# Gate magnitudes of 24 units written in place by ScalarE, signed gates kept in DRAM and reloaded

## What was changed

During the second half of the up products the finished signed gates of chunks 1 to 6 are stored to a new DRAM tensor, three units at a time. Then ScalarE overwrites two of each three units in `G` by their magnitude, each behind the sigmoid of the gate five further on. In the peak stage these 24 units are read where they lie; the other 24 have their magnitude made in the buffers `AB`, by ScalarE and VectorE in turn. In the down stage the signed gates of chunks 1 to 6 are loaded back into `G`, one chunk at a time. Some loops of ScalarE, VectorE and SyncE are unrolled.

```diff
@@ -60,6 +60,7 @@
     h_dram = nc.dram_tensor("h_scratch", (CHUNKS, P, TPC, D), F32, kind="Internal").ap()
     g_dram = nc.dram_tensor("gate_scratch", (UNITS, P, PAIR), F32, kind="Internal").ap()
     u_dram = nc.dram_tensor("up_scratch", (UNITS, P, PAIR), F32, kind="Internal").ap()
+    s_dram = nc.dram_tensor("signed_gate", (CHUNKS, P, UPC, PAIR), I16, kind="Internal").ap()
     wg_dram = nc.dram_tensor("w_gate_parts", (OT, P, 2, D), F16, kind="Internal").ap()
     wu_dram = nc.dram_tensor("w_up_parts", (OT, P, 2, D), F16, kind="Internal").ap()
     wd_dram = nc.dram_tensor("w_down_parts", (KD, 3, P, 2, D), F16, kind="Internal").ap()
...
@@ -835,35 +839,47 @@
                 i, k = divmod(n, UPC)
                 return G[:, peak_chunk(i) * UPC + k, :]
 
+            def free_buffer(s):
+                if s >= 3:
+                    dve.wait_ge(p_peaked, at(STAGED[s - 3]))
+
             def negated_gate(n):
 
-                if n > 0:
-                    dve.wait_ge(ga2_ready, at(n // 2 - 1))
+                i = DVE_MADE.index(n)
+                if i > 0:
+                    dve.wait_ge(ga2_ready, at(i - 1))
                 nc.vector.tensor_scalar(NG, gate_of(n), -1.0, None, ALU.mult).then_inc(ng_ready, 1)
 
             def gate_magnitude(n):
 
-                dve.wait_ge(ng_ready, at(n // 2))
-                nc.vector.tensor_tensor(AB[:, n % 3, :], gate_of(n), NG, ALU.max).then_inc(ga2_ready, 1)
-
-            dve.sem_inc(ng_ready, 1)
-            dve.sem_inc(ga2_ready, 1)
+                dve.wait_ge(ng_ready, at(DVE_MADE.index(n)))
+                free_buffer(STAGED.index(n))
+                nc.vector.tensor_tensor(AB[:, STAGED.index(n) % 3, :], gate_of(n), NG, ALU.max).then_inc(ga2_ready, 1)
+
+            def magnitude_of(n):
+
+                if n not in STAGED:
+                    q = peak_chunk(n // UPC) * UPC + n % UPC
+                    dve.wait_ge(gm_ready, at(KEPT.index(q)))
+                    return G[:, q, :]
+                if n == STAGED[0]:
+                    dve.wait_ge(ga_first, 1)
+                elif n in DVE_MADE:
+                    dve.wait_ge(ga2_ready, at(DVE_MADE.index(n)))
+                else:
+                    dve.wait_ge(ga_ready, at(ACT_MADE.index(n)))
+                return AB[:, STAGED.index(n) % 3, :]
+
             for n in range(UNITS):
                 if n > 1:
                     dve.wait_ge(p_peaked, at(n - 2))
-                if n % 2 == 0:
-                    if n + 2 < UNITS:
-                        negated_gate(n + 2)
-                    if n == 0:
-                        dve.wait_ge(ga_first, 1)
-                    else:
-                        dve.wait_ge(ga2_ready, at(n // 2))
-                else:
-                    if n + 1 < UNITS:
-                        gate_magnitude(n + 1)
-                    dve.wait_ge(ga_ready, at(n // 2))
+                if n + 2 in DVE_MADE:
+                    negated_gate(n + 2)
+                if n + 1 in DVE_MADE:
+                    gate_magnitude(n + 1)
+                magnitude = magnitude_of(n)
                 dve.wait_ge(ua_ready, at(n))
-                nc.vector.tensor_tensor_reduce(PJ[:, n % 2, :], AB[:, n % 3, :], UA[:, n % 3, :], 1.0, 0.0,
+                nc.vector.tensor_tensor_reduce(PJ[:, n % 2, :], magnitude, UA[:, n % 3, :], 1.0, 0.0,
                                                op0=ALU.mult, op1=ALU.max,
                                                accum_out=p_acc[:, n:n + 1]).then_inc(p_peaked, 1)
             step(nc.vector.tensor_tensor(tmp[:, 0:1], s_gg, s_u, ALU.mult))
...
@@ -883,7 +899,9 @@
                 nc.vector.tensor_tensor(OL[:, par, 0, :], OI[:, 0, 0:CHUNK], OH[:, par, 0, :],
                                         ALU.subtract).then_inc(half_ready, 1)
 
-            def product_units(c, par, ups=None):
+            def product_units(c, par, ups=None, reloaded=False):
+                if reloaded:
+                    dve.wait_ge(ld_sg[(c - 1) % 2], ((c - 1) // 2 + 1) * 16)
                 for k in range(UPC):
                     q, s = c * UPC + k, k % 2
                     up = UI[:, s, :] if ups is None else ups[:, k]
...
@@ -922,10 +940,10 @@
             product_units(0, 0, U0)
             step(nc.vector.tensor_scalar(c_out, s_p, w_undo, None, ALU.mult))
             step(nc.vector.tensor_scalar(c_out, c_out, gates[:, 1:2], None, ALU.mult))
-            with dve.Fori(0, CHUNKS // 2 - 1) as j:
-                product_units(j * 2 + 1, 1)
+            for j in range(CHUNKS // 2 - 1):
+                product_units(j * 2 + 1, 1, reloaded=True)
                 output_tiles(j, 0)
-                product_units(j * 2 + 2, 0)
+                product_units(j * 2 + 2, 0, reloaded=True)
                 output_tiles(j, 1)
             product_units(CHUNKS - 1, 1)
             output_tiles(CHUNKS // 2 - 1, 0)
...
@@ -1144,8 +1162,12 @@
                         act.wait_ge(sq_ready, at(UNITS - 1))
                     act.wait_ge(sq2_ready, at(q - 3))
                     nc.scalar.activation(GB[:, k % 3, :], G[:, q, :], ACT.Sigmoid, scale=s_g).then_inc(sig2_ready, 1)
-
-            with act.Fori(0, CHUNKS // 2 - 1) as c:
+                    if q - KEPT_LAG in KEPT:
+                        kept = q - KEPT_LAG
+                        act.wait_ge(st_sg[(kept // 3 - 2) % 3], ((kept // 3 - 2) // 3 + 1) * 16)
+                        nc.scalar.activation(G[:, kept, :], G[:, kept, :], ACT.Abs).then_inc(gm_ready, 1)
+
+            for c in range(CHUNKS // 2 - 1):
                 second_half(c)
             second_half(CHUNKS // 2 - 1, late=True)
 
...
@@ -1164,11 +1186,11 @@
                                      scale=c_u).then_inc(ua_ready, 1)
                 if n == 0:
                     act.wait_ge(gg_ready, at(UNITS - 1))
-                elif n % 2 == 0:
-                    q = peak_chunk(i) * UPC + k + 1
-                    if n > 1:
-                        act.wait_ge(p_peaked, at(n - 2))
-                    nc.scalar.activation(AB[:, (k + 1) % 3, :], G[:, q, :], ACT.Abs).then_inc(ga_ready, 1)
+                elif n + 1 in ACT_MADE:
+                    s = STAGED.index(n + 1)
+                    q = peak_chunk((n + 1) // UPC) * UPC + (n + 1) % UPC
+                    act.wait_ge(p_peaked, at(STAGED[s - 3]))
+                    nc.scalar.activation(AB[:, s % 3, :], G[:, q, :], ACT.Abs).then_inc(ga_ready, 1)
 
 
             for k in range(UPC):
...
@@ -1687,9 +1709,24 @@
             with sp.Fori(0, CHUNKS // 2 - 1) as c:
                 first_half(c, range(12))
             first_half(CHUNKS // 2 - 1, range(8))
-            with sp.Fori(CHUNKS // 2, CHUNKS - 1) as c:
+            def signed_out(u):
+
+                for h in range(UPC // 3, (CHUNKS - 1) * UPC // 3):
+                    if (3 * h + 2) // 2 == u:
+                        c, part = h // 2, slice(h % 2 * 3, h % 2 * 3 + 3)
+                        sp.wait_ge(gg_ready, at(3 * h + 2))
+                        if h >= 5:
+                            sp.wait_ge(gm_ready, at(KEPT.index(3 * h - 9)))
+                        sp.dma_start(s_dram[c][:, part], G[:, 3 * h:3 * h + 3, :]).then_inc(st_sg[(h - 2) % 3], 16)
+
+            def signed_back(c):
+
+                sp.dma_start(G[:, c * UPC:(c + 1) * UPC, :], s_dram[c]).then_inc(ld_sg[(c - 1) % 2], 16)
+
+            for c in range(CHUNKS // 2, CHUNKS - 1):
                 for k in range(UPC):
                     store(c + CHUNKS, k, u_dram, c * UPC + k)
+                    signed_out((c - CHUNKS // 2) * UPC + k)
 
             for s in range(3):
                 sp.wait_ge(st_stg[s], (UNITS // 3 + 5) * 16)
...
@@ -1702,6 +1739,7 @@
             for k in range(UPC):
                 sp.wait_ge(stg_ready, at((2 * CHUNKS - 1) * OT + 2 * k + 1))
                 sp.dma_start(u_dram[UNITS - UPC + k], LU[:, k, :]).then_inc(st_lu, 16)
+                signed_out(UNITS // 2 - UPC + k)
             sp.wait_ge(sq2_ready, at(UNITS - 1))
             for k in range(3):
                 load_up(UPC + k, k)
...
@@ -1739,10 +1777,15 @@
                     sp.wait_ge(st_out[par], (j + 2) * 16)
                     sp.dma_start(HB[:, par], h_dram[j * 2 + par + 2]).then_inc(ld_hb[par], 16)
 
-            with sp.Fori(0, CHUNKS // 2 - 1) as j:
+            sp.wait_ge(p_peaked, at(UNITS - 1))
+            signed_back(1)
+            for j in range(CHUNKS // 2 - 1):
                 up_units(j * 2 + 1)
+                signed_back(j * 2 + 2)
                 out_chunk(j, 0, True)
                 up_units(j * 2 + 2)
+                if j * 2 + 3 < CHUNKS - 1:
+                    signed_back(j * 2 + 3)
                 out_chunk(j, 1, True)
             up_units(CHUNKS - 1)
             out_chunk(CHUNKS // 2 - 1, 0, False)
...
@@ -1820,7 +1863,13 @@
     return {0: CHUNKS - 1, CHUNKS - 1: 0}.get(i, i)
 
 
-ACT_EVENTS = {"w_summed", "dev_ready", "squared", "whi_ready", "ghi_ready", "xn_ready", "xnh_ready", "exp_ready", "prh_ready", "stg_ready",
```

(10 more changed lines are left out.)

## The program it belongs to

```python
def act_qdq(x):
    qmax = 2.0 ** (ACT_BITS - 1) - 1.0
    scale = jnp.maximum(jnp.max(jnp.abs(x)) / qmax, 1e-12)
    return jnp.clip(jnp.round(x / scale), -qmax - 1.0, qmax) * scale
...
x = act_qdq(x)
up = act_qdq(x @ lpbq_dequant(w_up).T)
gate = act_qdq(x @ lpbq_dequant(w_gate).T)
sig = fixed_qdq_u16(jax.nn.sigmoid(gate))
gate = act_qdq(gate * sig)
o = act_qdq(gate * up)
return o @ lpbq_dequant(w_down).T
```

## The kernel as it stood

| | |
|---|---|
| time, median of 3 runs | 1122.78 us (1122.42 to 1125.06) |
| the profiled execution | 1128.42 us, span 1126.6 us |
| TensorE busy | 1014.0 us, 90% |
| VectorE busy | 867.3 us, 77% |
| ScalarE busy | 602.9 us, 54% |
| TensorE's last matmul of the up products ends | 781.6 us from the start |
| first peak operation on VectorE (L866) starts | 789.42 us from the start |
| ScalarE's longest wait in the peak stage | 5.13 us, up to 810.85, for `up_scratch` |
| store of one unit (512 KB), issue to landing | 3.7 us |
| load of one unit (512 KB), issue to landing | 5.0 us |
| down stage, busy in 900 to 930 us | TensorE 30.00, VectorE 14.83, ScalarE 6.91 us |

### Profiler output for the unedited kernel

How to read it: one execution, slowest core, us unless ns; L and a number is a source line. 1 busy time by engine, 2 the same in 40 slices (tenths; PEclk the granted TensorE clock), 3 DMA queues, 4 the chain that set the end, 5 groups by cost and what they waited for, 6 DMA issues and landing times.

```text
span 1126.6 us, 15707 instructions
## 1 busy us (share of the span) xinstructions
PE 1014.0 (90%) x4979; PEld 500.4 (44%) x4979; DVE 867.3 (77%) x1413; ACT 602.9 (54%) x993; POOL 140.5 (12%) x132
## 2 busy tenths in 40 slices
PE   3999899998999999999999999997002999999998
PEld 2555566564744444444444444443000444444443
DVE  6997887745778899877688899999899944455551
ACT  4667776655323233233899996766899222121220
POOL 1356566562000000000000000000000000000000
PEclk9999999999999999999999999999556999999999
DMA  9966977657476556678988862243995555444440
GB/s 281 316 121 152 219 186 161 154 138 174 152 206 195 155 171 189 192 251 238 258 292 305 293 228 112 104 156 124 248 370 190 187 187 187 156 167 158 144 157 37
DMA packets 197602, 217.26 MB, mean 193 GB/s; under 512 B 141234, under 2 KB 150706, under 8 KB 195378
## 3 DMA queue, kind: packets, MB, share of 16 engines
q1 hardware_dynamic: 196736, 216.57, 63.6%
q10 hardware_dynamic: 818, 0.13, 0.1%
HBM read 106.56 MB, written 76.55 MB: 163 GB/s over the span
## 4 chain that ended last, share of the span: by engine, by line
PE 82%; issue 9%; DVE 4%; DMA 2%; ACT 2%; POOL 1%; SPq 0%; ACTq 0%; POOLq 0%; DVEq 0%
PE bank L1318 42%; PE bank L1392 19%; PE bank L1236 6%; PE bank L1265 5%; PE bank L1411 3%; PE bank L1253 2%; PE bank L1251 2%; PE bank L1333 1%; DMA arena<-arena 1%; POOL arena L1448 1%; ACT arena L1007 1%; DMA arena<-in_L_xattn_rms_scale 1%; PE bank L1206 0%; PE bank L1248 0%; PE bank L1221 0%
## 5 line engine op out<-in xcount | busy, mean ns | idle before, releaser
L1318 PE MATMUL bank<-arena 128*128 (+1 forms) x2232 | 481.9, 379 | 0.0
L1318 PEld LDWEIGHTS bank<-arena 128*128 128x128 f16 x2232 | 218.4, 98 | 263.1
L1392 PE MATMUL bank<-arena 128*128 128x512 f16 x1008 | 217.7, 379 | 0.0
L1117 ACT ACTIVATE arena<-bank,arena 128x512 f32<-128x512 f32 x180 | 125.1, 706 | 149.1 <-PE bank L1318 110.2
L1392 PEld LDWEIGHTS bank<-arena 128*128 128x128 f16 x1008 | 98.6, 98 | 118.9
L1182 ACT ACTIVATE arena<-arena 128x1024 int16<-128x1024 f32 x42 | 48.3, 1151 | 161.6 <-DMA arena<-up_scratch 134.6
L902 DVE SCALAR_TENSOR_TENSOR arena<-arena 128x1024 int16<-128x1024 int16 x47 | 60.1, 1280 | 74.9 <-ACT arena L1182 74.6
L1236 PE MATMUL bank<-arena 128*128 128x512 f16 x384 | 89.3, 384 | 3.9 <-DVE arena L537 2.8
L1201 PE MATMUL bank<-arena 128*128 128x512 f16 (+1 forms) x67 | 17.5, 416 | 82.6 <-DVE arena L866 82.6
L1265 PE MATMUL bank<-arena 128*128 128x512 f16 x384 | 89.3, 384 | 2.5 <-DMA arena<-arena 2.5
L1432 POOL PARTITION_ALL_REDUCE arena<-arena x6 | 3.6, 596 | 602.5 <-DVE arena L748 258.3
(11 more groups left out here) (206 smaller groups left out, 1289.4 us busy)
## 6 DMA issues: line engine op xcount, KB each, us to landing
arena<-up_scratch SPq DMA_DIRECT2D x84, 512.0 KB, 5.0
gate_scratch<-arena SPq DMA_DIRECT2D x48, 512.0 KB, 3.8
arena<-gate_scratch SPq DMA_DIRECT2D x48, 512.0 KB, 5.0
up_scratch<-arena SPq DMA_DIRECT2D x48, 512.0 KB, 3.7
h_scratch<-arena SPq DMA_DIRECT2D x8, 1024.0 KB, 5.1
arena<-h_scratch SPq DMA_DIRECT2D x8, 1024.0 KB, 4.9
arena<-in_x SPq DMA_DIRECT2D x7, 1024.0 KB, 10.6
out<-arena SPq DMA_DIRECT2D x7, 1024.0 KB, 4.4
```

Of the source, the lines that this page charges most:

```text
L1117: nc.scalar.activation(STG[:, k % 3, o % 2, :], banks[o % MM][:, :], ACT.Copy, scale=(u_undo if up else g_undo)[:, o:o + 1]).then_inc(stg_ ...
L1318: last = nc.tensor.matmul(banks[o % MM][:, :], W[:, W_AT[o], a, k, :], XT[:, cx, x_part, k, :], start=i == 0, stop=i == 3 * KD - 1)
L1392: last = nc.tensor.matmul(banks[par * TPC + tt][:, :], part[:, par, o, tt * P:(tt + 1) * P], WD[:, o // KD, :, a, o % KD, :], start=i == 0 ...
```

## Timing with the edit

New time over old: 1.005, so close to no change.

The change made the kernel slower: 1129.99 us (median of 6 runs, 1126.51 to 1131.52) against 1122.47 us (6 runs, 1122.28 to 1125.06) for the kernel before. The ratio is 1.005, with a 95% interval of 1.0031 to 1.0069, so 3.5 to 7.7 us more; the medians are 7.5 us apart, at the upper end of that. The recorded execution took 1130.28 us, with a span of 1128.5 us, and is one of the six; the one of the kernel before, with 1128.42 us, lies above all of its timed ones.

A forecast was written before the change was run, and what follows sets the result against it. VectorE was taken to bound the peak stage, VectorE and TensorE the second half of the up products, TensorE the down stage. 1122.8 us, less 9 gained in the peak stage, plus 17 lost in the up products: about 1131; predicted 1130, range 1114 to 1140.

The forecast's parts named there:

- the mechanism: Up products, second half: ScalarE stands before an Abs until its gates are stored, so sigmoids come late to VectorE.
- both main terms: The 17 us lost in the up products and the 9 us gained in the peak stage.
- That VectorE has no slack in the second half of the up products: Second half of up products: VectorE and TensorE show no gap, while ScalarE is busy 20.4 of 30 us.
- The size of the loss: Up products: six gates take about 17 us against VectorE's 14; 18 us lost in six rounds, 13 if stores take 3.5.
- The gain in the peak stage: Peak stage, bounded by VectorE: twelve of 23 magnitudes at 0.95 us go, 11.4 us, of which 9 us kept.
- the wait for up values: Peak stage: the wait for the thirteenth unit's up values at 810 stays; some 2 us of gain fall before it.
- DMA in the peak stage: Peak stage: next units at 1.30 us each ask for about 400 GB/s, where 393 was reached with DMA engines full.
- The down stage: Down stage: TensorE sets the pace, 30.0 of 30 us at 900 to 930, so six reloads and unrolled loops cost nothing.
- The strongest way to the other side: Up products: VectorE never waits, as stores land soon enough or sigmoids run ahead; 1114 us; chance of faster 0.28.

## Looking back

### Why the prediction was right, and which terms were off

The forecast was slower, 1130 us, as the balance of a loss in the up products and a gain in the peak stage. 1129.99 us was measured, 3.5 to 7.7 us above the kernel before. The direction and the mechanism hold; both main terms were somewhat too large, and the closeness of the two medians is partly luck. The balance was put at 8 us; the two stages by themselves give 12.3 - 8.0 = 4.3 us, the ratio of the timed executions 5.6, and their medians 7.5.

**The main cause.** In the kernel with the change ScalarE writes the magnitude of a gate only after the signed gate has been stored, and it stands in its own order until then: 18.9 us in six waits in the trace of the change. The sigmoids behind it come late, and VectorE, which bounds the second half of the up products together with TensorE, waits 11.5 us for them. The up products took 496.9 us instead of 484.6. With only the position of these operations (Abs) moved, from five gates behind the sigmoid to seven, all 24 Abs and all stores and reloads still in place, the wait for stores fell to 1.2 us, the up products took 484.6 us again, and the kernel took 1117.19 us, 0.7% less than before the change (interval 0.42 to 0.97%).

**That VectorE has no slack in the second half of the up products.** This step held. Between 710 and 740 us it was busy 30.00 of 30 us before the change and 25.99 with it; TensorE was busy 30.00 both times, since the lost time came out as a longer tail: TensorE's last up product ended at the same point, and VectorE's last reduction 12.0 us later (796.1 against 784.1).

**The size of the loss.** The forecast followed one loop from a finished gate through its store, the Abs and the next sigmoids, got about 17 us for six gates, and 18 us lost in six rounds, of which the sum took 17, or 13 us if a store took 3.5 us. A round took 16.35 us, where VectorE by itself takes 14.2 (two gates in 4.72 us), and the loss was 12.3 us. The term that was mis-sized is the store: estimated at 4.4 us from the 3.7 us of a 512 KB store, it landed with 768 KB after 3.3 us in the median, and after 4.2 us at most. The 3.7 us were the median of 48 stores over the whole of the up products. Those that the kernel before issued from 680 to 750 us, in the stage that the change touches, landed sooner:

```profile
L1624 SPq DMA_DIRECT2D up_scratch<-arena x14: 340/340/348, 682.0 to 746.2; - x14
...
DMA to landing us min/median/max: 2.6/2.6/2.7
```

From 2.6 us, and the 409 GB/s of the peak stage for the other 256 KB, an estimate for 768 KB is 3.2 us. So the trace of the kernel before held the right size, in the rows of the stage itself. The Trainium skill, page "DMA: Bandwidth & Descriptors", section "Anatomy of one DMA — SWDGE (gpsimd) path", gives a fixed part of about 2 us and 436 GB/s for the rest, stated for the GpSimd path, while these stores go by SyncE's queue; by that an estimate for 768 KB is 3.8 us, and the measured 3.3 us lies a little under it.

**The gain in the peak stage.** The forecast took 11.4 us for twelve magnitudes that VectorE no longer makes, took off some 2 us for the wait for up values, and kept 9. By the traces the stage went from 78.8 to 70.8 us, 8.0 us less, and a kernel with the shorter peak stage alone was 6.4 us faster than the kernel before (4.3 to 8.4). The wait was mis-sized. The loads of the up values of the third chunk in line are issued behind twelve loads of down weights (18.95 us of issue), and the operation that needs them starts 22.8 us after the first peak operation, where it was 22.7 before. By the program's order three of the twelve dropped magnitudes lie ahead of that operation, 3 x 0.95 = 2.9 us, and the wait takes them back: VectorE, which arrives earlier, waits 6.1 us where it waited 3.2, and a second wait is 0.7 us (at 830.85) where it was 0.3. So its waits grew from 3.6 to 6.8 us, and 11.4 - 3.2 = 8.2 us, beside 8.0 measured. That the two agree so closely says little, as two recordings of the kernel before differ by 1.2 us in this stage. That the queue of loads sets the time is read from the traces; no kernel with another order was run.

**DMA in the peak stage.** The forecast doubted that 1.30 us for a unit could be fed, with 393 GB/s seen before. It could: six units took 7.81 us at 409 GB/s, with DMA full.

**The down stage.** The forecast had the six reloads and the unrolled loops cost nothing. The rest of the down stage behind its first chunk took 221.2 or 221.3 us in each kernel, with and without them.

**The strongest way to the other side** was that the store lands soon enough for VectorE not to wait, with 1114 us. That did not happen at the distance that the change has; two gates more of distance bring it about but for 1.2 us of ScalarE's waits, with 1117.19 us, or 4.7 to 10.9 us less than the kernel before.

### What to carry to other kernels

An operation that must wait for a store or a load should not stand in the order of an engine whose next results a saturated engine needs; the free time of that engine (ScalarE was idle for a third) says nothing about it. Follow the loop once round with the durations of the trace, from the result that is stored to the operation behind the wait and on to what the bound engine needs next: if it is longer than that engine's own time for the same work, move the waiting operation later, here by two gates (one was not tried), at no cost in work. Take the time of a store or a load from the stage where the new one will stand, not from the median of the whole kernel: here 2.6 us instead of 3.7. When a stage is made faster, look at which waits in it end at a fixed time, because they give part of the gain back.

### What the runs showed beside that

TensorE's clock fell back between the filler matmuls and the first down product in some executions and not in others. The fillers are 22 matmuls near the end of the peak stage whose results nobody reads; they keep TensorE running. In the first recording of the kernel before they had reached full clock at 868, ended early, left 2.4 us of idle time, and the clock fell to half (0.50, 1.2 GHz) as the down products began:

```profile
868.00:870.00 2.00, 2.00 (x11) 0.89 (x10) 1.77 (x6) 2.00 (x3) 0.10 (x1) 1.00 0.00 0
870.00:872.00 2.00, 0.45 (x3) 0.00 (x0) 1.50 (x5) 2.00 (x3) 0.25 (x1) 1.00 0.00 0
872.00:874.00 2.00, 1.16 (x6) 0.51 (x6) 1.87 (x5) 1.84 (x2) 0.00 (x0) 0.96 0.00 0
874.00:876.00 2.00, 2.00 (x6) 0.76 (x5) 1.93 (x4) 0.00 (x0) 0.00 (x0) 0.50 0.48 115
```

In the trace of the change the clock rose later, the fillers took 7.74 us instead of 6.32, only 1.0 us of idle time was left, and the clock stayed at full level:

```profile
872.00:874.00 2.00, 2.00 (x8) 0.74 (x7) 1.41 (x5) 2.00 (x3) 0.35 (x1) 0.64 0.00 0
874.00:876.00 2.00, 1.40 (x7) 0.44 (x5) 1.79 (x7) 2.00 (x3) 0.00 (x0) 1.00 0.00 0
876.00:878.00 2.00, 1.62 (x8) 0.79 (x9) 1.93 (x5) 1.36 (x2) 0.00 (x0) 1.00 0.00 0
```

The first down chunk took 32.6 us in the two recorded executions with 2.4 and 2.5 us of idle time (this one, and that of the kernel with the magnitudes written two gates later), and 30.8 to 30.9 us in the other four, which had 1.0 to 1.6 us. It is worth 1.7 to 1.8 us, and it came with and without the change, so it is no part of the result. That the idle time makes the clock fall was not tried by itself. The Trainium skill, page "TensorE: Matmul & The Clock Gate", section "Part 1: The HAM clock gate (the "warmup" mystery)", has it that "the default state is throttled, and activity releases the throttle"; the rows agree as far as they go, with 0.50 throughout the peak stage, where TensorE does nothing.
